# A recurrent layer on eight cores: six x pairs, in part in the place of spent weights, and other orders on four engines

### What does this kernel compute?

```python
xn = layernorm(x)                       # x: 16 x 2048 x 1024, float32
q, k = xn @ W_q.T, xn @ W_k.T           # 8 heads of 64
v = xn @ W_v.T                          # 1024 wide
b = (q * k).sum(-1) / 8                 # per head
a = -softplus(xn @ W_alpha_w.T + W_alpha_b).sum(-1)
# per head, in logarithms, over the sequence:
#   L_t = logaddexp(a_t + L_{t-1}, b_t)
#   S_t = exp(a_t) S_{t-1} + exp(b_t) v_t ;  y_t = sum over heads of S_t / exp(L_t)
s = y @ W_o.T
g = silu(xn @ base_w.T + base_b + 2 * sum_e gating_e * (xn @ lora_A) @ lora_B_e)
out = x + s * g                         # gating: softmax over 8 experts, in bfloat16
```

### What does the change do?

NX goes from 5 to 6. Tiles x[4] and x[5], Gs and vb lie in `shared`, where W_v and W_o are until their product is made; so the load of pair 4 waits for the product, and the small inputs pass through E and not through Gs. SyncE issues the loads of a pass first and the second store last. GpSimd copies stb first, and waits for Lp before it adds the residual. ScalarE copies both xnT and the first value half before the chain's exponential, and the second value half before the exponentials of Ws. cN has two tiles. VectorE does half the statistics before alpha and the gates after both products of q and k. In the passes that fill the pipeline, the next pair is transposed between q and k, into r[1] and r[2], and the keys of q = 1 go to k2.

```diff
-NX = 5
+NX = 6
...
+        shared = sb("shared", [128, 16384], BF16)
+        wv = shared[:, 0:8192]
+        wo = shared[:, 8192:16384]
+        later = shared[:].bitcast(F32)
...
+        x = [[sb(f"x{i}_{s}", [128, D]) for s in range(2)] for i in range(4)]
+        x += [[later[:, (2 * i + s) * D:(2 * i + s + 1) * D] for s in range(2)] for i in range(2)]
...
+        Gs = [later[:, (4 + s) * D:(5 + s) * D] for s in range(2)]
+        vb = [shared[:, (12 + s) * D:(13 + s) * D] for s in range(2)]
...
-        cN = sb("cN", [128, 16])
+        cN = [sb(f"cN{i}", [128, 16]) for i in range(2)]
...
+        def tr_bank(p):
+            return 1 if p < 3 else 0
+        def k_bank(p, q):
+            return r[0] if q == 0 else k2 if p < 3 else r[1]
# SyncE
                     l, c2, b = it + 4, it + 2, it
-                    if ok(b - 1):
-                        store(b - 1, 0)
+                    if l > 3 and ok(l):
+                        if l == 4:
+                            e.wait_ge(s["wvop"], 16)
+                        load(l, 0)
+                        load(l, 1)
                     if ok(c2):
                         e.wait_ge(s["Lp"], c2 + 1)
...
                     if ok(b - 1):
-                        store(b - 1, 1)
+                        store(b - 1, 0)
                     if ok(c2):
                         e.wait_ge(s["lw"], 32 * (c2 + 1))
...
-                    elif l > 3 and ok(l):
-                        load(l, 0)
-                        load(l, 1)
+                    if ok(b - 1):
+                        store(b - 1, 1)
# GpSimd
                         p = b - 1
+                        e.tensor_copy(stb[:], st[:])._wait_ge(s["st"], p + 1).then_inc(s["stb"], 1)
+                        if ok(c2):
+                            e.wait_ge(s["Lp"], c2 + 1)
                         for q in range(2):
                             xt = x[p % NX][q]
                             e.tensor_tensor(xt[:], Gs[q][:], xt[:], op=ALU.add)._wait_ge(
                                 s["sg"], 4 * p + 2 * q + 2).then_inc(s["res"], 1)
-                            if q == 0:
-                                e.tensor_copy(stb[:], st[:])._wait_ge(s["st"], p + 1).then_inc(s["stb"], 1)
# ScalarE, it < 0
-                        xnt(0)
-                        xnt(1)
+                        if a == 0:
+                            xnt(0)
+                            xnt(1)
...
                         qcopy(1)
+                        if 0 <= a < 2:
+                            xnt_of(a + 1, 0)
+                            xnt_of(a + 1, 1)
# ScalarE, it >= 0
                         xnt(0)
+                        xnt(1)
+                        vh0(0)
                         chexp()
-                        xnt(1)
                         lnz_()
-                        vh0(0)
                         cweights()
+                        vh0(1)
                         wexp(0)
-                        vh0(1)
                         wexp(1)
# VectorE, cN_()
-                            if c2:
-                                e.wait_ge(s["wsub"], 2 * c2)
+                            if c2 >= 2:
+                                e.wait_ge(s["wsub"], 2 * c2 - 2)
# VectorE, it < 0
                         qk(1)
+                        heads()
+                        gates()
                         cN_()
-                        gates()
-                        heads()
# VectorE, it >= 0
                         chain()
-                        cN_()
                         vh1(0)
                         wred(0)
                         vh1(1)
+                        cN_()
                         wred(1)
+                        stats((0,))
                         alpha(0)
                         logits()
                         alpha(1)
-                        stats()
+                        stats((1,))
                         qk(0)
+                        qk(1)
+                        heads()
                         gates()
-                        qk(1)
                         normalise()
-                        heads()
# TensorE, it < 0
-                            xn_t()
+                            if a == 0:
+                                xn_t(0)
                             alphas()
                             heads_t(a - 1)
+                            queries()
                             router()
-                            qs_ks()
+                            if a < 2:
+                                xn_t(a + 1)
+                            keys()
                             c_t()
```

More of the change, by code:

```diff
@@ L74, in build_nc @@
         wb = sb("wb_h", [128, 8192], BF16)
-        wv = sb("wv_h", [128, 8192], BF16)
-        wo = sb("wo_h", [128, 8192], BF16)
+        shared = sb("shared", [128, 16384], BF16)
+        wv = shared[:, 0:8192]
+        wo = shared[:, 8192:16384]
+        later = shared[:].bitcast(F32)
         rm = sb("rm_h", [128, 128], BF16)
@@ L87, in build_nc @@
         losel = sb("losel", [128, 2])
-        x = [[sb(f"x{i}_{s}", [128, D]) for s in range(2)] for i in range(NX)]
+        x = [[sb(f"x{i}_{s}", [128, D]) for s in range(2)] for i in range(4)]
+        x += [[later[:, (2 * i + s) * D:(2 * i + s + 1) * D] for s in range(2)] for i in range(2)]
         xn = [sb(f"xn{s}", [128, D], BF16) for s in range(2)]
@@ L95, in build_nc @@
         E = sb("E", [128, 2048])
-        vb = [sb(f"vb{s}", [128, D], BF16) for s in range(2)]
-        Gs = [sb(f"Gs{s}", [128, D]) for s in range(2)]
+        Gs = [later[:, (4 + s) * D:(5 + s) * D] for s in range(2)]
+        vb = [shared[:, (12 + s) * D:(13 + s) * D] for s in range(2)]
         st = sb("st", [128, 512])
@@ L157, in _ @@
                 load(0, 0)
-                e.wait_ge(s["prep"], 1)
-                for j in (1, 3):
-                    e.dma_start(Gs[1][32 * j:32 * j + 2, 0:512], dwab.to_broadcast([2, 512])).then_inc(s["alb"], 16)
                 load(0, 1)
+                e.dma_start(E[:, 1024:1536], dwab.to_broadcast([128, 512])).then_inc(s["alb"], 16)
                 e.dma_start(rbB[:], drb.to_broadcast([128, 8])).then_inc(s["small"], 16)
                 for j in range(4):
-                    e.dma_start(Gs[1][32 * j:32 * j + 2, 512:1024],
-                                dbb[:, (j % 2) * 512:(j % 2 + 1) * 512].to_broadcast([2, 512])).then_inc(s["small"], 16)
+                    e.dma_start(E[32 * j:32 * j + 32, 1536:2048],
+                                dbb[:, (j % 2) * 512:(j % 2 + 1) * 512].to_broadcast([32, 512])).then_inc(s["small"], 16)
                 for q in range(2):
-                    e.dma_start(Gs[0][64 * q:64 * q + 64, :], dlb).then_inc(s["small"], 16)
+                    e.dma_start(E[64 * q:64 * q + 64, 0:1024], dlb).then_inc(s["small"], 16)
                 for l, name in ((1, "wal"), (2, "wq")):
@@ L265, in _ @@
                             ins = e.tensor_scalar(E[:, j * 128:(j + 1) * 128], Lbc[:, j * 128:(j + 1) * 128],
-                                                  cN[:, j:j + 1], 0.0, op0=ALU.subtract, op1=ALU.max)
+                                                  cN[c2 % 2][:, j:j + 1], 0.0, op0=ALU.subtract, op1=ALU.max)
                             if j == 0:
@@ L275, in _, with xnt_of @@
                     l, a, c2, c, b = it + 4, it + 3, it + 2, it + 1, it
+                    def xnt_of(p, q):
+                        e.activation(out=xnT[p % NT][q][:], in_=r[tr_bank(p) + q][:].bitcast(BF16),
+                                     func=AF.Copy)._wait_ge(s["tr"], 2 * p + q + 1).then_inc(s["xnt"], 1)
                     def xnt(q):
                         if ok(a):
-                            e.activation(out=xnT[a % NT][q][:], in_=r[q][:].bitcast(BF16),
-                                         func=AF.Copy)._wait_ge(s["tr"], 2 * a + q + 1).then_inc(s["xnt"], 1)
+                            xnt_of(a, q)
                     def vh0(q):
@@ L408, in _ @@
             def _(e):
-                e.memset(Gs[1][:], 0.0).then_inc(s["prep"], 1)
                 e.memset(zer[:], 0.0).then_inc(s["prep"], 1)
@@ L418, in alpha_bias @@
                     e.wait_ge(s["const"], N_CONST)
[L419 to L422, removed]
+                    e.wait_ge(s["alb"], 16)
+                    e.tensor_copy(brow[:], E[:, 1024:1536]).then_inc(s["prep"], 1)
+                    e.scalar_tensor_tensor(brow[:], brow[:], losel[:, 0:1], E[:, 1024:1536],
+                                           op0=ALU.mult, op1=ALU.add)._wait_ge(s["prep"], 5).then_inc(s["prep"], 1)
                 def gate_small():
                     e.wait_ge(s["small"], 112)
[L426 to L430, removed]
+                    e.tensor_copy(ubrow[:], E[:, 1536:2048]).then_inc(s["prep"], 1)
+                    e.tensor_copy(lb[:], E[:, 0:1024]).then_inc(s["prep"], 1)
+                    e.scalar_tensor_tensor(ubrow[:], ubrow[:], losel[:, 0:1], E[:, 1536:2048],
```

(52 more changed lines are left out.)

### Where does the old version spend its time?

The page is one execution under the profiler, slowest core; times in us unless marked ns, Lnnn a source line. Parts: engine busy times, 40 slices in busy tenths (PEclk is TensorE's granted clock), DMA queues, the critical chain, the costliest instruction groups (busy, mean ns, idle before and its releaser), DMA issues.

```text
span 606.4 us, 8489 instructions; the slowest of 8 cores (589.7 to 606.4 us)
## 1 busy us (share of the span) xinstructions
PE 525.0 (87%) x2864; PEld 236.9 (39%) x2864; DVE 388.7 (64%) x724; ACT 265.2 (44%) x454; POOL 293.4 (48%) x367
## 2 busy tenths in 40 slices
PE   0676799999699897989998998999899989988994
PEld 0333344444344343434443444444344434433431
DVE  2387446486757486595868576868687875753422
ACT  0324423445436272543736463737363634533411
POOL 6000073483462537355473627463738374647433
PEclk9989699999999798999999899999999989997998
DMA  8999920221505033141404050504131130212111
GB/s 163 216 206 172 220 82 24 66 74 71 139 35 175 1 110 101 43 167 36 175 35 175 1 207 3 198 11 162 50 149 61 72 138 36 105 43 97 69 71 69
DMA packets 14273, 61.03 MB, mean 101 GB/s; under 512 B 2060, under 2 KB 2316, under 8 KB 11416
## 3 DMA queue, kind: packets, MB, share of 16 engines
q1 hardware_dynamic: 12360, 51.02, 23.8%
q0 software_dynamic: 1872, 9.47, 9.4%
HBM read 53.05 MB, written 16.91 MB: 115 GB/s over the span
## 4 chain that ended last, share of the span: by engine, by line
PE 39%; DVE 26%; DMA 21%; ACT 5%; issue 3%; POOL 3%; SPq 1%; POOLq 0%; DVEq 0%
PE r L642 27%; DMA x<-x 10%; DVE xx L486 5%; DVE bst L546 5%; DMA wk_h<-wk 5%; DMA Ls<-Lp 4%; PE r L658 3%; DVE Gs L624 3%; DVE Ws L445 3%; PE r L810 3%; PE r L771 2%; DMA Lbc<-Ls 2%; ACT xnT L279 2%; POOL E L265 2%; DVE Mx L483 2%
## 5 line engine op out<-in xcount | busy, mean ns | idle before, releaser
L265 POOL TENSOR_SCALAR E<-Lbc,cN 128x128 f32<-128x128 f32 x256 | 189.0, 758 | 85.6 <-DMA Lbc<-Ls 85.3
L642 PE MATMUL r<-wb_h,xnT 128*128 128x512 bf16 x512 | 133.5, 408 | 0.0
L247 POOL TENSOR_TENSOR x<-Gs,x 128x1024 f32<-128x1024 f32 x32 | 76.7, 2397 | 84.1 <-DVE Gs L624 84.1
L642 PE MATMUL r<-wvo_h,xnT 128*128 128x512 bf16 x512 | 113.1, 379 | 1.5 <-DVE Gs L624 1.5
L624 DVE TENSOR_TENSOR Gs<-Gs,r 128x512 f32<-128x512 f32 x64 | 39.7, 682 | 98.4 <-PE r L810 98.4
L402 ACT ACTIVATE Gs<-r 128x512 f32<-128x512 f32 x64 | 38.2, 597 | 107.3 <-PE r L771 107.3
L642 PEld LDWEIGHTS r<-wb_h,xnT 128*128 128x128 bf16 x512 | 51.7, 103 | 70.1 <-issue 20.6
L642 PEld LDWEIGHTS r<-wvo_h,xnT 128*128 128x128 bf16 x512 | 49.3, 98 | 59.1 <-issue 2.3
L252 POOL TENSOR_SCALAR_AFFINE_SELECT Wb<-Ws 128x256 bf16<-128x256 f32 x16 | 6.6, 411 | 135.4 <-DVE Ws L445 135.4
L445 DVE TENSOR_REDUCE Ws<-E 128x128 f32<-128x1024 f32 x32 | 61.9, 1936 | 10.0 <-ACT E L290 10.0
L642 PE MATMUL r<-wal_h,xnT 128*128 128x512 bf16 x256 | 63.4, 405 | 0.0
(11 more groups left out here) (102 smaller groups left out, 643.2 us busy)
## 6 DMA issues: line engine op xcount, KB each, us to landing
x<-x SPq DMA_DIRECT2D x32, 512.0 KB, 7.6
Lbc<-Ls SPq DMA_DIRECT2D x16, 1024.0 KB, 6.0
out<-x SPq DMA_DIRECT2D x32, 512.0 KB, 2.7
wv_h<-wv POOLq DMA_DIRECT2D x2, 1024.0 KB, 34.5
wo_h<-wo POOLq DMA_DIRECT2D x2, 1024.0 KB, 45.8
wb_h<-wb POOLq DMA_DIRECT2D x2, 1024.0 KB, 59.5
wal_h<-wal POOLq DMA_DIRECT2D x2, 512.0 KB, 11.1
wq_h<-wq POOLq DMA_DIRECT2D x2, 512.0 KB, 18.0
```

The source lines that it names most:

```text
L247: e.tensor_tensor(xt[:], Gs[q][:], xt[:], op=ALU.add)._wait_ge(s["sg"], 4 * p + 2 * q + 2).then_inc(s["res"], 1)
L265: ins = e.tensor_scalar(E[:, j * 128:(j + 1) * 128], Lbc[:, j * 128:(j + 1) * 128], cN[:, j:j + 1], 0.0, op0=ALU.subtract, op1=ALU.max)
L642: ins = e.matmul(dst, xt[:, k * 128:(k + 1) * 128], w[:, k * cols + c0:k * cols + c0 + blk], start=(first and k == 0), stop=(last and k == 7))
```

### How long did it take before?

| | before |
|---|---|
| time, median of 3 runs | 603.72 us (598.47 to 607.33) |
| the profiled execution, its own time | 607.91 us |
| its span, slowest core | 606.4 us (589.7 to 606.4 us over the cores) |
| PE busy | 525.0 us (87%) |
| DVE busy | 388.7 us (64%) |
| ACT busy | 265.2 us (44%) |
| POOL busy | 293.4 us (48%) |
| mean granted TensorE clock, slowest core | 0.959 of full |
| GB/s moved, 20 to 50 us and 100 to 130 us | 207 and 71 |

### Did it help?

Change in run time: -5.2%.

| | before | after |
|---|---|---|
| time, median of 4 runs | 602.13 us | 571.09 us (570.54 to 571.12) |
| ratio, 95% interval | | 0.948 (0.940 to 0.955) |
| span of the slowest core, profiled | 606.4 us | 569.5 us |
| PE busy | 525.0 us (87%) | 510.9 us (90%) |
| first and last update of st | 141.7 and 598.8 us | 138.9 and 560.3 us |

A forecast was written before the change was run, and what follows sets the result against it. TensorE sets the pace, with VectorE's in-order stream up to q times k closing the loop in most passes; 603.7 - 16 (passes) - 6 (start) = 581.7 us, predicted as 582 us, range 568 to 598.

The forecast's parts named there:

- The bound: Main passes: VectorE's in-order stream up to q times k closes the loop in most passes; PE waits 26.1 us there.
- its 1 to 1.3 us: Main passes: net gain counted per pass, over 16 passes 16 to 20 us, below the 26.1 us wait; 16 taken.
- The three savings: Main passes: early x load, GpSimd's additions held until Lp, and half the statistics ahead of alpha shorten VectorE's stream.
- the load that no longer waits for a store: Main passes: a sixth x pair lets loads start early; 13.5 us of statistics waiting for x in 8 passes should go.
- the subtraction that no longer runs beside GpSimd's addition: Main passes: the chain's first subtraction falls from 2.25 to 0.29 us, about 1.9 us a pass.
- the statistics moved ahead: Main passes: half the statistics moves ahead of alpha and shortens VectorE's stream; no separate size given.
- What ScalarE takes back: Main passes: the first exponential of Ws follows both value copies, so much of the 1.9 us becomes VectorE idle time.
- The clock: TensorE's clock recovery was expressly not counted in the forecast.
- The start: Before the passes: PE's waits on freed bank (4.4 us), gT (4.2) and xnT (3.7) are met; 6 of 12.3 counted.
- The slower case of the forecast: Main passes: reductions and q times k come 1 us later, 16 us in all, about 614 us; over 2% slower 0.05.

### Why was the prediction right, and which of its terms were not?

**Main cause.** The kernel got 5.2% faster (571.1 us against 602.1) because VectorE reaches its first product of q and k earlier, 2.14 us in the pass read, and TensorE's gate waits for that product: these waits fell from 26.1 us in 12 passes to 3.6 in 12, 1.9 us a pass. Two parts of the change do this together: the x loads that no longer follow the store of the pass before, and the wait that keeps GpSimd's residual additions behind Lp. With these two, the changes ahead of the main passes, and the old orders of ScalarE and VectorE the kernel took 571.6 us; without the wait 583.0 us, of whose gain about 3 us arise ahead of the first update of the state st; with the wait but with late loads, in the kernel before, 635.6 us. The new orders of ScalarE and VectorE gave nothing on top (571.1 us).

**The bound: right, the count of passes not.** The forecast took VectorE's in-order stream up to q times k as the loop that closes the passes, and the waits that fell bear it out. But it multiplied its 1 to 1.3 us by 16 passes. The last three have no product of q and k, and they got longer: 64.7 us in place of 61.3, since VectorE's reductions there stand idle behind both of ScalarE's value copies (one waited 4.03 us; with the old orders 0.58, and the three took 59.3 us). The twelve intervals before them gained 39.0 us.

**The three savings: two right, one not.** It named the load that no longer waits for a store, the subtraction that no longer runs beside GpSimd's addition, and the statistics moved ahead. The subtraction went from 2.25 to 0.29 us, and the wait for x (0.87 us in the pass shown) is gone. The statistics do not shorten the stream: both halves stand ahead of the first q times k in either order. With VectorE's old order alone put back the kernel took 578.0 us, 6.9 more, but there the stream is only 0.35 us longer (16.11 against 15.76), by VectorE's copy cN. There it waited 1.65 us for a transpose of TensorE; in the new order it does not wait, and 1.29 us return as the wait for ScalarE. The forecast did not name this. The new orders of ScalarE and VectorE together gained nothing. Nor did the forecast see that the savings hang on each other. The wait for Lp puts the first residual addition of a pass over 5 us later (with the wait alone in the kernel before it starts 4.6 us after the update of st starts, and without it 1.0 us ahead). With the old load behind that store, statistics came late, and the wait alone cost 33 us (635.6 against 602.1 us).

**What ScalarE takes back: too large.** The forecast gave ScalarE's new order much of the 1.9 us of the subtraction, and so left 1 to 1.3 us a pass. VectorE's two waits for ScalarE's exponentials grew by 0.66 and 0.56 us, that for its logarithm shrank by 0.31, so 0.91 us was taken back, and a pass is 2.14 us shorter (31.89 to 29.75 us). The 0.66 is a table load: ScalarE loads the exponential's table for 1.28 us only after the value copy, and the subtraction's result, there at 319.92 us, waits 0.69 us for its end. The Trainium skill ("ScalarE: Activation LUTs", section "What ACT_TABLE_LOAD costs") gives the load as 1283 ns, with which the trace agrees, and 1380 ns of drain beside it. Of the drain this trace shows none: the value copy ended at 319.30 us and the exponential began at 320.61.

**The clock: left out, and about 10 us.** The passes took 35.7 us less (from the first to the last update of st) where 16 were forecast. TensorE's waits fell by 25.6 us (38.6 to 13.0, all waits of its engine from 105 us on). The other 10 us are clock: TensorE was busy for 417.7 us before and 407.1 after with the same work. This is the slowest core, which sets the time. The other cores of the kernel before differ: the quickest took 440.7 us for the same stretch, with 410.4 busy, so against it the clock makes up some 3 us of 19. Before, the granted clock was 0.94, 0.89, 0.94 and 0.94 in the stretches from 160 to 280 us, after it was 1.00 in all from 160 to 490. In one pass the engine was idle for 1.97 us, and behind that two groups of eight matmuls took 2.49 and 2.54 us, in part at the 1.2 GHz level, in place of 1.73 at 2.4. The runs between say the same. With the wait for Lp alone taken from the changed kernel TensorE waited 16.4 us more for q times k and the time grew by 23.7, with clocks of 0.94 in three stretches and 5.1 us more of busy time in the full passes; with both orders put back the same step cost 9.3 us of wait and 11.5 us of time, at full clock from 100 to 490 us. This rests on the rows of several kernels, not on a run that changed the clock alone.

**The start: 6 us forecast, 2.8 measured.** (By the medians over the cores it is 3.6: the first update of st comes at 141.3 to 143.7 us before and at 137.2 to 138.9 after.) TensorE's waits ahead of the passes for freed banks and for ScalarE's copies gT and xnT (12.3 us) are gone as forecast. But the next pair's transposes now stand between queries and keys in TensorE's order, and there they waited twice for xn, 16.7 us in all, behind statistics that waited 7.1 us for that pair's x. The first transposes of all began at 10.3 us in place of 18.6, but alpha's weights then let TensorE wait 5.0 us and the queries' 2.9 us. The product of the weights began at 79.4 us in place of 81.3, and in other kernels with the same passes ahead at up to 81.6, so much of this varies from run to run.

**The slower case of the forecast** was 614 us, by the chain's exponential moving behind copies and L's broadcast behind a store. It did not come: the broadcast landed later (GpSimd waited 48.1 us for it in 13 waits, 23.9 before), but GpSimd had room, and nobody waited for the subtraction that follows.

**The sum.** 16 + 6 = 22 us were forecast, 31 us measured, inside the range. The middle of it was missed by 11 us: two misses of one sign, the gain of a pass (1.9 to 2.1 us where 1 was summed, since ScalarE took back less) and the clock (10 us), outweigh the start's 3 us and the 3.4 us that the last three passes lost.

### What carries over to other kernels?

Before moving work later on one engine, follow what it frees: here the addition frees a store, the store a ring tile, the tile a load, and the load stands ahead of the critical product, so the same wait gained 11.5 us with a deeper ring and early loads, and lost about 33 us without. Look at the passes that empty a pipeline by themselves: an order that helps the full ones (0.34 us each here) can lose as much there (5.4 us). Test the parts of such a change in pairs and not only one by one. And where TensorE's granted clock dips in the passes before, removing its idle time can bring more than that time; where it is full, it brings about that time.

### What did the runs show of the hardware?

- A VectorE subtraction of two SBUF tiles takes 0.29 us alone and 2.25 us when GpSimd's addition of 2.46 us has begun 0.35 us before it; VectorE's copies out of PSUM (0.69 us beside the additions, 0.68 without) and its reductions (1.99 and 1.94 us) took nearly the same.
- ScalarE's load of the exponential's table took 1.28 us. In the changed kernel it ran from 319.32 to 320.60 us and the exponential, whose data were there at 319.92, began at 320.61. In the kernel before it ran from 313.86 to 315.14 us, while the exponential waited for its data until 318.39, and so cost nothing.
- With late x loads and the hold the granted clock was below full in every 30 us stretch from 130 to 610 us, as low as 0.83, and the mean of a core 0.904 to 0.914, against 0.965 to 0.974 in the changed kernel.
